# Reordering the first tiles of a decoder layer: split of x, column sums and the first K and Q products

## The diff under test

The low part of x of tile 0 is made by VectorE, ahead of its first weight chunk; GpSimd only waits for it. TensorE's first K product is written out with the column-sum matmuls of chunks 0 and 1 between its chunks and those of chunks 2 and 3 behind it. K of tile 1 comes ahead of Q of tile 0 and of the column sums of Wq. ScalarE copies the column sums of Wk behind the first chunk of Wq, and normalises tile 1 ahead of the copy of Wq's column sums. VectorE centres K of tile 0 behind the first low chunk of Wq, and centres K of tile 1 and Q of tile 0 behind the statistics of tile 2.

```diff
@@ gpsimd
-            xT_lo(0)
+            pool.wait_ge(s["xTl_set"], 1)
             xT_lo(1)
             norm_scale(1, 0, 0, "qmul", 0)
             norm_scale(1, 1, 0, "qmul", 0)
@@ scalar
             xT_hi(1)
-            for c in range(DC):
+            weight_hi("wq", wqh, wq_s, 0)
+            column_sum("wk", 0, psX)
+            for c in range(1, DC):
                 weight_hi("wq", wqh, wq_s, c)
-            column_sum("wk", 0, psX)
             first_norm(0)
             x_hi(0)
             xT_hi(2)
+            first_norm(1)
             column_sum("wq", 1, psY[0])
-            first_norm(1)
             k_hi(0)
             xT_hi(3)
             x_hi(1)
@@ vector
+            dve.wait_ge(s["xTh_set"], 1)
+            split_lo(xTl[:, 0, :], xt[:, 0, :], xTh[:, 0, :], "xTl_set")
             for c in range(DC):
                 weight_lo("wk", wkh, wkl, wk_s, c)
             x_statistics(0)
             weight_lo("wq", wqh, wql, wq_s, 0)
+            k_centre(0)
             norm_bias(1, 0, 0)
             for c in range(1, DC):
                 weight_lo("wq", wqh, wql, wq_s, c)
-            k_centre(0)
             x_statistics(1)
             k_mul(0)
-            q_centre(0)
             norm_bias(1, 1, 0)
             x_statistics(2)
+            k_centre(1)
+            q_centre(0)
             q_mul(0)
-            k_centre(1)
             k_lo(0)
             k_add(0)
             k_mul(1)
@@ tensor
-            def column_sums(name, hi, lo, ps):
+            def column_sums(name, hi, lo, ps, first=0, last_c=DC):
 
                 pe.wait_ge(s["ones_set"], 1)
-                for c in range(DC):
+                for c in range(first, last_c):
                     pe.matmul(ps[:, :], ones_r[:, :], hi[:, c, :], start=c == 0, stop=False)
                     last = pe.matmul(ps[:, :], ones_r[:, :], lo[:, c, :], start=False, stop=c == DC - 1)
-                last.then_inc(s[f"{name}_sum"], 1)
+                if last_c == DC:
+                    last.then_inc(s[f"{name}_sum"], 1)
+
+            def first_k_product():
+
+                pe.wait_ge(s["xTl_set"], 1)
+                for c in range(DC):
+                    pe.wait_ge(s["wk_lo"], c + 1)
+                    for k, (a, m) in enumerate(((xTh, wkh), (xTh, wkl), (xTl, wkh))):
+                        last = pe.matmul(psK2[0][:, :], a[:, 0, c * P:(c + 1) * P], m[:, c, :],
+                                         start=c == 0 and k == 0, stop=c == DC - 1 and k == 2)
+                    if c < 2:
+                        column_sums("wk", wkh, wkl, psX, c, c + 1)
+                last.then_inc(s["K_done"], 1)
+                column_sums("wk", wkh, wkl, psX, 2)
@@
             first_products()
-            k_product(0)
-            column_sums("wk", wkh, wkl, psX)
+            first_k_product()
+            k_product(1)
             q_product(0)
             column_sums("wq", wqh, wql, psY[0])
-            k_product(1)
             k_product(2)
             q_product(1)
             pe.wait_ge(s["wsum_set"], 2)
```

## What the kernel has to compute

```python
def attn(x, Wq, Wk, Wv, Wo):            # x is _layernorm(x), 2 x 2048 x 512, 16 heads of 32
    q = split_heads(x @ Wq)
    k = split_heads(x @ Wk)
    v = split_heads(x @ Wv)
    q = jax.nn.relu(_rope(q, cos, sin))
    k = jax.nn.relu(_rope(k, cos, sin))
    v_pad = jnp.pad(v, ((0, 0), (0, 0), (0, 0), (0, 1)), constant_values=1.0)
    vk = jnp.einsum('bhke,bhkd->bhed', v_pad, k)
    num = jnp.einsum('bhed,bhld->bhle', vk, q)
    return (num[..., :-1] / (num[..., -1:] + EPS)) ... @ Wo
```

## Where the time went without the edit

| | us |
|---|---|
| median of 3 runs | 525.33 (525.24 to 525.71) |
| profiled execution, time | 525.32 |
| profiled execution, span | 522.6 |
| TensorE matmuls busy | 514.0 (98%) |
| TensorE weight loads busy | 415.5 (80%) |
| VectorE busy | 449.1 (86%) |
| ScalarE busy | 314.0 (60%) |
| GpSimd busy | 412.3 (79%) |
| share of the chain of waits on TensorE | 92% |

### One profiled run, no edit

One profiled execution on the slowest core, in us unless ns is written; L12 is line 12 of the kernel. 1 busy time (PEld: TensorE's weight loads), 2 busy tenths in 40 slices (PEclk: granted clock), 3 DMA queues, 4 the chain that ended last, 5 costly groups with the idle time before them and its releaser, 6 DMA issues.

```text
span 522.6 us, 9418 instructions
## 1 busy us (share of the span) xinstructions
PE 514.0 (98%) x2514; PEld 415.5 (80%) x2529; DVE 449.1 (86%) x1098; ACT 314.0 (60%) x746; POOL 412.3 (79%) x519
## 2 busy tenths in 40 slices
PE   8999999999999999999999999999999999999996
PEld 7788888888878888888887879888888888888752
DVE  6898988898878868988987678999999999998886
ACT  6343333423565333334243466999999999999994
POOL 2788978877667769987886566689999999999665
PEclk9999999999999999999999999999999999999999
DMA  8237212218212112122111012133334434333323
GB/s 281 87 95 229 81 58 65 79 43 275 67 40 82 40 41 81 48 75 71 52 35 67 2 41 56 43 84 102 101 103 101 102 102 102 103 101 100 103 73 120
DMA packets 42003, 46.15 MB, mean 88 GB/s; under 512 B 21472, under 2 KB 21856, under 8 KB 41952
## 3 DMA queue, kind: packets, MB, share of 16 engines
q1 hardware_dynamic: 41952, 45.57, 29.1%
HBM read 33.62 MB, written 8.39 MB: 80 GB/s over the span
## 4 chain that ended last, share of the span: by engine, by line
PE 92%; SPq 2%; ACT 2%; DMA 1%; DVE 1%; issue 1%; ACTq 0%; DVEq 0%
PE bank L1565 67%; PE bank L1777 7%; PE bank L1823 4%; PE bank L1745 3%; PE bank L1766 2%; SPq L312 2%; PE bank L1717 1%; PE bank L1797 1%; PE bank L1732 1%; PE bank L1798 1%; PE bank L1666 1%; DMA q_x<-in_wk 1%; DMA wo_s<-wo_s 1%; PE bank L1786 1%; PE bank L1787 1%
## 5 line engine op out<-in xcount | busy, mean ns | idle before, releaser
L1565 PE MATMUL bank<-wqh,R 128*128 128x512 f32 x384 | 131.5, 403 | 0.0
L1565 PE MATMUL bank<-wkh,R 128*128 128x512 f32 x384 | 130.2, 400 | 1.0 <-DVE wkl L998 0.8
L1565 PE MATMUL bank<-R 128*128 128x512 f32 x384 | 93.0, 391 | 0.0
L563 ACT ACTIVATE R<-yo 128x512 fp32r<-128x512 f32 (+1 forms) x34 | 21.5, 633 | 113.2 <-PE bank L1565 112.1
L1565 PEld LDWEIGHTS bank<-wkh,R 128*128 128x128 f32 x384 | 72.2, 188 | 17.9 <-POOL R L387 1.0
L1565 PEld LDWEIGHTS bank<-wqh,R 128*128 128x128 f32 x384 | 72.3, 188 | 17.1 <-DVE F L1036 0.4
L1565 PEld LDWEIGHTS bank<-R 128*128 128x128 f32 x384 | 72.1, 188 | 16.4 <-issue 0.9
L387 POOL TENSOR_TENSOR R<-yo,R 128x512 fp32r<-128x512 f32 x32 | 41.5, 1298 | 50.6 <-ACT R L563 50.6
L1565 PE MATMUL bank<-wkl,R 128*128 128x512 f32 x192 | 76.0, 396 | 0.0
L1565 PE MATMUL bank<-wql,R 128*128 128x512 f32 x192 | 75.9, 395 | 0.0
L377 POOL TENSOR_TENSOR F<-F 128x256 f32<-128x256 f32 x64 | 58.2, 910 | 9.4 <-DVE F L1036 7.6
(11 more groups left out here) (145 smaller groups left out, 1146.6 us busy)
## 6 DMA issues: line engine op xcount, KB each, us to landing
xin<-in_x SPq DMA_DIRECT2D x64, 256.0 KB, 2.8
yo<-in_x_T SPq DMA_DIRECT2D x32, 256.0 KB, 2.8
out<-yo SPq DMA_DIRECT2D x29, 256.0 KB, 3.1
wo_s<-wo_s SPq DMA_TRANSPOSE x108, 2.4
q_x<-in_wk SPq DMA_DIRECT2D x4, 256.0 KB, 4.3
q_x<-in_wq SPq DMA_DIRECT2D x4, 256.0 KB, 5.7
q_x<-in_rhs_T SPq DMA_DIRECT2D x1, 1024.0 KB, 5.6
q_x<-in_wa_T SPq DMA_DIRECT2D x1, 1024.0 KB, 8.8
```

Source lines behind the costliest of these rows:

```text
L563: act.activation(dst, src, ACT.Copy).then_inc(s[name], 1)
L1565: last = pe.matmul(ps, a(c), m(c), start=opens and c == 0 and k == 0, stop=closes and c == n - 1 and k == 2)
```

## Measured

About level: a run takes 0.27% more time than it did.

The changed kernel takes 526.85 us (median of 10 runs, 525.99 to 527.45), the kernel before 525.46 us (10 runs, 524.59 to 525.95). The ratio is 1.0027, 95% interval 1.0018 to 1.0035: slower by 1.39 us. The profiled execution has a span of 524.0 us (522.6 before) at the same granted clock of 1.0.

A forecast was written before the change was run, and what follows sets the result against it. The prediction took nearly always busy TensorE as the bound, so when it reaches each product, with data there, counts. A swallowed 0.47 us gain and Y 0.5 to 1.4 us later summed to +1.0 on 525.33: 526.3 us, range 525.4 to 526.9.

The forecast's parts named there:

- The delay of the column sums of Q: K of tile 1 ahead of Q of tile 0 on TensorE: Q's column sums end 2.34 us later, copy at 18.55 us.
- GpSimd's string: GpSimd's rotary sums, scale of tile 2, low part of x: ends 24.9 to 25.8 us, Y 0.5 to 1.4 us later.
- the lower end: GpSimd's low part of normalised x of tile 0 ends at 24.9 us, without the slowing by VectorE in its 1.19 us row.
- The early gain of 0.47 us: First K product on TensorE: chunk 0's column sums fit into the gap ahead of 7.25 us, giving 0.47 us.
- The gain is swallowed: At Y of tile 0 on TensorE: its start 0.5 to 1.4 us later swallows the gain ahead of it.
- the rival of 524.9 us: GpSimd's string moves less, the first Y product isn't late, the 0.47 us stay: 524.9 us; no chance of its own.
- Nothing behind gives the delay back: Behind Y of tile 0: TensorE has no later wait of this stage, so the 0.5 to 1.4 us delay stays.

## Review

### Why the prediction was right

The change made the kernel slower by 1.39 us (526.85 against 525.46 us, ratio 1.0027, interval 1.0018 to 1.0035). The main cause is one wait: TensorE's first Y product (the normalised x of tile 0 times its finished K) now stands 1.32 us for GpSimd. GpSimd makes the low part of that x only behind the rotary sums of Q of tile 0, though what it needs was ready at 14.65 us, ten microseconds before. These sums became late because K of tile 1 runs ahead of Q of tile 0. Two kernels show it. With that low part alone moved ahead of the rotary sums in GpSimd's list, the changed kernel took 525.81 us against 525.84 for the kernel before (ratio 0.9998, 0.9988 to 1.0009). And with only the product order and the VectorE and ScalarE orders that belong to it, on the kernel before, the time was 527.50 against 525.84 us (1.0034, 1.0023 to 1.0046), with the same wait of 1.30 us. How much the moved split and the interleaved sums take off that loss isn't resolved, as the intervals overlap.

The prediction point by point:

- **Direction and chain: right.** It forecast 526.3 us (525.4 to 526.9), and gave the road of the loss: column sums of Q, their copy, centring, rotary products, rotary sums, scale, low part of x, Y product. The new chain of waits goes through just these steps from 18.63 to 26.06 us.
- **The size: on the low side.** The forecast was +1.0 us, the measured rise 1.39 us, and 526.85 us lies just under the upper end of the range; the kernel before was measured 0.13 us above the 525.33 us that the forecast started from. The prediction gave the better chance (0.47) to a change within 0.2%, and 0.41 to what was measured, 0.27% slower; the interval begins at 0.18%, so the two are hardly told apart.
- **The delay of the column sums of Q: right.** Their copy was expected at 18.55 us and started at 18.63; the rotary products were expected to end at 21.35 and ended at 21.56 us. Of the rest, 0.08 us is the later copy, and 0.13 us lies between the end of the copy and the start of the centring (19.23 to 19.36 us), which the sum of durations had left out.
- **GpSimd's string: the term that was taken too small.** The prediction let it end between 24.9 us (GpSimd not slowed by VectorE) and 25.8 us (the 4.47 us of before again), and the sum used about the middle. The reason given for the lower end carries half of it: the slowed rotary sum of before (1.19 us) would lose 0.45 us at the unslowed 0.74 us, which gives 25.35; the rest needs the first operation of the scale, slowed too (0.64 us instead of 0.19), which it didn't name. Measured, the string took 25.92 - 21.56 = 4.36 us, nearly that of before. The scale's operation did shrink to 0.19 us, but now both rotary sums ran beside VectorE's low part and sum of K of tile 0 and took 1.12 and 1.19 us, where before only the second was slowed. So the Y product came 1.48 us later, slightly beyond the stated 0.5 to 1.4 us.
- **The early gain of 0.47 us: 0.39 us in the trace, nothing in the time.** The first chunk of the K product started 0.53 us earlier (5.64 instead of 6.17 us), and the two column-sum matmuls of chunk 0 did fit ahead of the second chunk, which itself started 0.07 us later (7.32 instead of 7.25). All the sums ended at 11.10 instead of 11.49 us. But in the kernel with the product order and its lists alone they ended at 11.10 us too, without any filling: there the transfers came early enough that only the first chunk was waited for. The gap that was to be filled is in some executions not there. With the split by VectorE and the interleaved sums alone the kernel took 525.51 against 525.08 us (1.0005, 0.9997 to 1.0014), no gain shown: TensorE reached Q earlier and then waited 0.38 us for Wq's second low chunk.
- **The gain is swallowed: right, but by a wait as well that the prediction didn't name.** It said that the late Y product swallows the gain. In fact it is gone before TensorE comes to the Y product, and the 1.32 us wait only hides that: the K product of tile 2 waits 0.28 us for GpSimd's low part of the raw x of tile 2, which can be made only when Q of tile 0 is done. So the last matmul ahead of the Y product starts at 24.34 us instead of 24.21. This also speaks against the rival of 524.9 us, in which the Y product isn't late and the gain stays: with the wait of the Y product taken away the kernel took 525.81 against 525.84 us, with no gain.
- **Nothing behind gives the delay back: right.** The K product behind the first Y product moved from 27.41 to 28.89 us, the same 1.48 us, and the span from 522.6 to 524.0.
- **The product order alone**, with the old VectorE and ScalarE lists, took 528.22 against 525.84 us (1.0053, 1.0034 to 1.0073). In its one trace the Y product starts 1.0 us later than with the new lists (27.06 against 26.05 us), so these hold the delay down; the times of the two kernels aren't clearly apart.
- **Not foreseen:** the centring of K moved ahead of Wq's low chunks costs time when Q comes first on TensorE again. The changed kernel with only the old product order and its lists put back took 527.25 against 525.84 us (1.0021, 1.0008 to 1.0034), with a wait of 1.61 us for the second low chunk; with the centring and the copy of the column sums of K put back too, 525.51 against 525.08 us. In the changed kernel the early centring costs nothing that was measured: with it and the copy put back the time was 526.81 against 525.08 us (1.0034, 1.0022 to 1.0047), and the wait on GpSimd 1.29 us.

That a VectorE and a GpSimd operation can slow one another shows in plain rows. Before the change VectorE's first weight split ran beside GpSimd's split of x; after it GpSimd was idle there:

```profile
4.72 1.30 DVE L998 TENSOR_TENSOR wkl<-q_x,wkh 128x512 fp32r<-128x512 f32 x1 [2.79 <-ACT wkh L563]
```

```profile
4.80 0.69 DVE L999 TENSOR_TENSOR wkl<-q_x,wkh 128x512 fp32r<-128x512 f32 x1
```

GpSimd's own split of x was not slowed there (1.27 us, and 1.29 us at 15.27 us, with VectorE idle for most of it). The rotary sums show the other side: in the changed kernel 1.12 and 1.19 us beside VectorE's operations on K, and 0.73 us at 18.79 us with VectorE idle. The Trainium skill, page "SBUF — State Buffer", section "Who interferes with whom", states that a VectorE instruction with two SBUF inputs contends with a GpSimd instruction that reads SBUF; by that rule, these rows agree.

### What to carry to other kernels

When a product is moved behind another on a busy TensorE, follow its result through every engine's list to the next thing TensorE needs, and look at what else waits in those lists. Here an operation that had long been ready stood in GpSimd's order behind late work, and moving that one entry took the loss away. A gap at the start that hangs on the arrival of a transfer is not a sure place to gain from, since it was there in some executions and not in others. And before a change is taken apart, see which moves only work together: an early centring was free with one product order and cost about 1.4 us with the other.

### What the runs showed of the hardware

The first matmuls of the K product were not equally fast in all executions. In the kernel with the low part of x moved up, TensorE's timeline reads

```profile
6.28 0.63 PE L1599 MATMUL bank<-wkl,R 128*128 128x512 f32 x1
6.70 0.60 PE L1599 MATMUL bank<-wkh,R 128*128 128x512 f32 x1
7.13 0.41 PE L1588 MATMUL bank<-wkh,ones 128*128 128x512 f32 x1
7.38 0.39 PE L1589 MATMUL bank<-wkl,ones 128*128 128x512 f32 x1
```

with starts 0.42 to 0.43 us apart (6.28 to 6.70, 6.70 to 7.13), then 0.23 to 0.25 us; the changed kernel has 0.22 to 0.24 us from its second matmul on. The kernel with the old product order put back shows the slow spacing too (6.27, 6.70, 7.13 us). The granted clock reads 1.00 in all three, so the rows don't show a fall of the clock, and why these matmuls were slow stays open. The Trainium skill, page "TensorE: Matmul & The Clock Gate", section "Part 1: The HAM clock gate (the "warmup" mystery)", gives 426.7 ns from start to start for 512 columns while the array is cold and 215.7 ns once it is warm, and says that the number of slow matmuls at the start varies from run to run; the 0.42 to 0.43 us agree with the first figure, the fast 0.22 to 0.25 us lie a little above the second, and no granted-clock row here shows a change.
